# Scatters of two tiles' scaled rows issued together, every second tile

## Chip, cores and metric

One core of a Trainium2 chip runs the whole kernel. The metric is the device time of one execution in microseconds (us); the median over the runs counts. The core's engines are TensorE (PE in the profile), VectorE (DVE), ScalarE (ACT), GpSimd (POOL) and SyncE (SP).

## The reference

One layer on 4 sequences of 1024 tokens with 256 features: a pre-norm attention with 16 heads and a causal window of 64 keys, then a pre-norm mixture of 8 experts with the two best chosen per token, and a shared expert. The part around the change is the mixture:

```python
scores = sigmoid(xf @ gate_w.T + lb_bias)
topw, topi = jax.lax.top_k(scores, 2)
topw = topw / (topw.sum(-1, keepdims=True) + 1e-08)
for e in range(8):
    m = topi == e
    wmean = (topw * m).sum() / jnp.maximum(m.sum(), 1)
    y = _mlp(xf, expert_gate_w[e], expert_up_w[e], expert_down_w[e])   # silu(x g) * (x u) @ d
    out = out + jnp.where(m.any(axis=-1)[:, None], y * wmean, 0)
out = out + _mlp(x, shared_gate_w, shared_up_w, shared_down_w)
```

## The kernel before

The order of every engine's work is written out by hand, engine by engine, with semaphores between them; loops are unrolled. Each engine and each DMA queue works off its own list in order.

The kernel has three stages. In the first, attention goes over 16 groups of 256 tokens, and with it the routing; GpSimd scatters each token's normalised row, twice, into a region of its expert in `z_slots` (L498).

The second stage is the tile stage. The experts' regions are cut into 128-row tiles, 71 at most (`NTS`). SP loads the rows of each tile into one of eight slots of `zin` (L393), up to eight tiles ahead: the load of tile t waits until tile t-8 was transposed (`s_T`) and its places were taken (`s_ds`). TensorE transposes them (L884, `rows_T`), ScalarE copies the high part (L1105) and VectorE makes the low part (L1510, `rows_lo`); TensorE multiplies by gate and up (L554 within `tile_gate_up`), ScalarE applies silu (L1119), VectorE multiplies (L1516, `hidden`), TensorE transposes the hidden rows (L901), both other engines split them again (L1124, L1520), and TensorE multiplies by down (`tile_down`). ScalarE scales the result by the tile's weight into one of eight slots of `yo` (L1131, `scaled`); `yo` is the memory that the page calls vm. Three tiles are in work at a time, in the order `rows_T(t+2)`, `tile_gate_up(t+1)`, `hidden_T(t)`, `tile_down(t-1)` on TensorE, and likewise on the others.

VectorE computes for each tile the row of `y_rows` that each of its 128 rows goes to (L1527, `destinations`, into column m = t % 8 of `dest`). GpSimd, which does nothing else in this stage, waits for a tile's scaled rows (`s_y1`) and its places (`s_ds`) and then issues the indirect DMA (L539). Its landing raises `s_ysc[m]`; `scaled` and `destinations` of tile t+8 wait for that before they write the slot again.

The third stage: SP waits for all scatters (L405) and loads the rows of `y_rows` by 256 tokens (L401). GpSimd adds the two rows of each token (L547), VectorE adds the sum to the residual (L1548, `combined`). Meanwhile TensorE does what is left of the shared expert, 22 units of `gate_up` (L554) and `down` (L805); ScalarE's silu (L1080) and VectorE's product (L1378, `hidden_of`) stand between the two, VectorE's L1386 takes the result over, and SP stores the output (L414). On VectorE, `combined` and `hidden_of` stand in one list; the down product of a unit comes two units of gate and up after its own.

Of the kernel before, what the change touches and what calls it, by code (L numbers as in the profile page):

```python
# [38 lines left out]
K = 2  # L39
# [3 lines left out]
def expert_tiles(T):  # L43

    return (K * T + E * (P - 1)) // P
# [12 lines left out]
def layer(nc, x, wqkvo, wgate, bias, wffn, identity, consts, out):  # L58
    T = x.shape[0]
# [5 lines left out]
    NTS = expert_tiles(T)  # L65
# [6 lines left out]
    with ExitStack() as ctx:  # L72
        def sb(name, shape, dt=F32):
            return ctx.enter_context(nc.sbuf_tensor(name, shape, dt))

        def sem(name):
            return ctx.enter_context(nc.semaphore(name))
# [59 lines left out]
        dest = sb("dest", [P, 8], I32)  # L137
# [9 lines left out]
        yo = vm[:, :, :, :, :].rearrange("p a t h d -> p (a t h d)").rearrange("p (b c) -> p b c", b=8)  # L147
# [84 lines left out]
        s_zin, s_ysc = [sem(f"rows_loaded_{i}") for i in range(8)], [sem(f"rows_out_{i}") for i in range(8)]  # L232
# [15 lines left out]
        y_rows = nc.dram_tensor("y_rows", (K * T, D), F32, kind="Internal").ap()  # L248
        zT_dram = nc.dram_tensor("zT_scratch", (NG, P, 2 * KT * GT), F32, kind="Internal").ap()

        def wait_apart(eng, s, value):


            if not isinstance(value, int):
                value = eng.to_reg(value)
                eng.wait_ge(s_w, 16)
            eng.wait_ge(s, value)
# [18 lines left out]
        def sweep_tiles(eng, tile, begin=None):  # L276

            def eight(q):
                if begin:
                    begin(q)  # L280
                for m in range(min(8, NTS - 8 * q)):
                    tile(q, m)
            for q in range(-(-NTS // 8)):
                eight(q)

        def later(q, m, d):

            return 8 * q + m + d, q + (m + d) // 8, (m + d) % 8
# [3 lines left out]
        with nc.Block() as block:  # L292
# [125 lines left out]
            def _(eng):  # L418
# [115 lines left out]
                def rows_out(q8, m8):  # L534

                    t, q, m = later(q8, m8, 0)
                    wait_apart(eng, s_y1, t + 1)
                    wait_apart(eng, s_ds, t + 1)
                    eng.indirect_dma_start(y_rows, bass.IndirectOffsetOnAxis(ap=dest[:, m:m + 1], axis=0),  # L539
                                           yo[:, m, :], None, bounds_check=K * T - 1, oob_is_err=False  # L540
                                           ).then_inc(s_ysc[m], 16)
                sweep_tiles(eng, rows_out)

                for g in range(NG):
# [1080 lines left out]
```

## Time and profile before

| what | value |
|---|---|
| median of 3 runs | 575.45 us |
| the runs | 576.86, 575.45, 570.83 us |
| profiled execution: time, span | 575.33 us, 573.2 us |
| mean granted TensorE clock | 0.964 of full speed |
| TensorE busy | 519.2 us |
| GpSimd busy | 225.9 us |
| scatters of scaled rows (L539) | 71, from 391.4 to 522.1 us |

Times within the profile count from the start of the span of the profiled execution, which is 2.1 us shorter than that execution's time. A row of an engine says when an instruction started, how long it took, its line, what it writes and reads, how many were merged, and in brackets how long the engine sat idle before it and what ended that.

### The profile page before, as it was taken

To read this page: it belongs to the slowest core of one execution; us is meant where nothing else is said; L and a number is where in the kernel's file an instruction comes from. 1 tells how busy PE (TensorE), PEld (TensorE's weight loads), DVE (VectorE), ACT (ScalarE), POOL (GpSimd) and SP (SyncE) were. 2 spreads that over 40 slices of the span, in tenths; PEclk is the share of its full clock that TensorE was granted. 3 is DMA by queue.
4 is the path that set the end of the run, shared out by engine and by line. 5 is a ranking of instruction groups with operands and counts; after the bars stand their busy time and mean duration, and the time that the engine had idled before them with its cause. 6 is when DMAs were issued, how large, how long until landed. Compare 5 with 4: busy or idle time off the path is not lost.

```text
span 573.2 us, 16275 instructions
## 1 busy us (share of the span) xinstructions
PE 519.2 (91%) x5561; PEld 428.1 (75%) x5561; DVE 402.6 (70%) x1268; ACT 329.4 (57%) x760; POOL 225.9 (39%) x418
## 2 busy tenths in 40 slices
PE   7799999999998999999999879878988889789997
PEld 4566777777776777777777658868887878778996
DVE  6566788888888889888878666655654555553564
ACT  4567786875776777676676422316755566652111
POOL 5000112244244235424423526623654555553751
PEclk9899999998989999998999867899998999999999
DMA  6250101321321321321111123776544444435994
GB/s 203 75 185 4 39 4 39 93 77 46 99 67 48 107 85 33 95 87 39 61 69 59 50 100 129 234 239 226 154 144 127 140 138 150 138 104 166 401 398 152
DMA packets 42559, 68.84 MB, mean 120 GB/s; under 512 B 9709, under 2 KB 28656, under 8 KB 42481
## 3 DMA queue, kind: packets, MB, share of 16 engines
q1 hardware_dynamic: 33984, 43.16, 23.6%
q0 software_dynamic: 6480, 17.31, 8.6%
q10 hardware_dynamic: 2016, 7.34, 3.8%
q8 instruction: 47, 0.77, 0.6%
q14 instruction: 32, 0.25, 0.1%
HBM read 36.39 MB, written 32.06 MB: 119 GB/s over the span
## 4 chain that ended last, share of the span: by engine, by line
PE 77%; DVE 14%; issue 6%; ACT 2%; POOL 0%; ACTq 0%; DVEq 0%; POOLq 0%
PE ps L554 40%; PE ps L613 7%; PE ps L643 5%; PE ps L805 5%; DVE rmax L1180 4%; PE ps L624 3%; PE ps L652 3%; PE ps L608 2%; PE ps L884 2%; DVE stats L1159 2%; DVE xs L1213 2%; PE ps L629 2%; PE ps L565 2%; PE ps L901 2%; PE ps L658 1%
## 5 line engine op out<-in xcount | busy, mean ns | idle before, releaser
L554 PE MATMUL ps<-wF,wA 128*128 x639 | 105.6, 305 | 10.6 <-issue 6.1
L498 POOL DMA_INDIRECT z_slots<-z,slot x64 | 65.0, 1016 | 127.1 <-PE ps L613 106.8
L554 PEld LDWEIGHTS ps<-wF,wA 128*128 128x128 f32 x639 | 85.8, 191 | 19.6 <-issue 18.1
L539 POOL DMA_INDIRECT y_rows<-vm,dest x71 | 69.6, 981 | 76.1 <-DVE dest L1527 33.1
L1180 DVE TRANSPOSE_TENSOR_REDUCE rmax<-ps 128x32 f32<-128x1024 f32 x64 | 79.6, 1244 | 19.4 <-PE ps L613 18.5
L983 ACT ACTIVATE probs<-ps 128x1024 f32<-128x1024 f32 x64 | 65.6, 1025 | 32.6 <-PE ps L629 31.2
L554 PE MATMUL ps<-yT,wA 128*128 128x256 f32 x384 | 68.6, 307 | 1.5 <-DVE yT L1153 1.5
L613 PE MATMUL ps<-bd,kT 64*128 64x256 f32 x512 | 70.0, 395 | 0.0
L554 PEld LDWEIGHTS ps<-yT,wA 128*128 128x128 f32 x384 | 53.6, 197 | 4.7 <-issue 2.1
L613 PEld LDWEIGHTS ps<-bd,kT 64*128 64x128 f32 x512 | 51.9, 199 | 5.9
L1510 DVE TENSOR_TENSOR wA<-ps,wA 128x256 fp32r<-128x256 f32 x71 | 30.1, 424 | 31.2 <-ACT wA L1105 26.6
L1080 ACT ACTIVATE vt<-ps 128x256 f32<-128x256 f32 x32 | 12.3, 384 | 58.6 <-PE ps L554 58.5
L968 ACT ACTIVATE bd<-qs,cst 128x512 f32<-128x512 f32 x62 | 43.2, 725 | 0.1
L1131 ACT ACTIVATE vm<-ps,tile_w 128x256 f32<-128x256 f32 x71 | 34.3, 483 | 14.4 <-PE ps L554 12.8
L1119 ACT ACTIVATE vt<-ps 128x128 f32<-128x128 f32 x71 | 20.1, 282 | 30.8 <-PE ps L554 21.4
L1516 DVE TENSOR_TENSOR vt<-vt,ps 128x128 f32<-128x128 f32 x71 | 20.1, 284 | 23.7 <-ACT vt L1119 15.6
L805 PE MATMUL ps<-wD,vt 128*128 128x256 f32 x128 | 33.5, 389 | 0.4 <-DVE vt L1378 0.4
L554 PE MATMUL ps<-wA,yT 128*128 128x256 f32 x192 | 33.8, 302 | 0.0
L436 POOL TENSOR_TENSOR rstd<-mv,epsb 128x2 f32<-128x2 f32 x32 | 6.2, 193 | 66.2 <-DVE mv L1165 66.2
L1105 ACT CAST wA<-ps 128x256 fp32r<-128x256 f32 x71 | 26.7, 378 | 8.7 <-PE ps L884 8.4
L1185 DVE TENSOR_REDUCE negm<-ps 32x32 f32<-32x128 f32 x64 | 17.7, 277 | 18.9 <-PE ps L624 14.8
L554 PE MATMUL ps<-wA,oT 128*128 128x256 f32 x192 | 30.4, 296 | 0.3 <-DVE logits L1231 0.3
(194 smaller groups left out, 1154.2 us busy)
## 6 DMA issues: line engine op xcount, KB each, us to landing
z<-z_slots SPq DMA_DIRECT2D x71, 136.0 KB
zT_scratch<-zT SPq DMA_DIRECT2D x16, 512.0 KB
bd<-y_rows SPq DMA_DIRECT2D x8, 512.0 KB, 10.2
out<-xs SPq DMA_DIRECT2D x16, 256.0 KB, 7.8
wraw_of<-wffn SPq DMA_DIRECT2D x10, 384.0 KB
xs<-x SPq DMA_DIRECT2D x7, 512.0 KB, 3.9
wA<-zT_scratch ACTq DMA_DIRECT2D x7, 512.0 KB, 6.0
shift<-negs SPq DMA_DIRECT2D x128, 2.0 KB
```

The source lines that it names most:

```text
L498: eng.indirect_dma_start(z_slots, bass.IndirectOffsetOnAxis(ap=slot[:, c, j, t:t + 1], axis=0), z[:, c, t, :], None, bounds_check=E * REGI ...
L539: eng.indirect_dma_start(y_rows, bass.IndirectOffsetOnAxis(ap=dest[:, m:m + 1], axis=0), yo[:, m, :], None, bounds_check=K * T - 1, oob_is ...
L554: mm = eng.matmul(out, lhsT(a), rhs(b), start=start and n == 0, stop=stop and n == 2, skip_group_check=skip)
L613: mm = eng.matmul(S[n % 2][:, c, m * QH * WIN:(m + 1) * QH * WIN], kT[rows[c], par, m, n:n + 2, :].rearrange("p a c -> p (a c)"), bd[rows[ ...
L643: mm = eng.matmul(into[32 * i:32 * i + 32, r, :], v[:, par, n // 2, h, :], probs[:, n % 2, h * WIN:(h + 1) * WIN], start=True, stop=True)
L805: mm = eng.matmul(bank(2 + (g + GA) % 2)[:, t, :], hf[:, i % NU, t * P:(t + 1) * P], wD[:, e, :], start=e == 0 and t == 0, stop=e == NS - ...
L968: spread = eng.activation(bd[:, par, :, :, h, :], qs[:, :].rearrange("p (m n q) -> p m n q", m=KT, n=BPG), ACT.Copy, scale=const("quad")[: ...
L983: eng.activation(probs[:, n % 2, :], S[n % 2].rearrange("p a c -> p (a c)"), ACT.Exp, scale=HD ** -0.5).then_inc(s_P, 1)
L1105: eng.copy(z1[:, m % 2, 0, :], ps[:, 4 + m % 2, 0:D]).then_inc(s_zh, 1)
L1131: eng.activation(yo[:, m, :], ps[:, 2 + m % 2, 0:D], ACT.Copy, scale=w).then_inc(s_y1, 1)
L1180: eng.tensor_reduce(rmax[:, n % 2, 0:32], S[n % 2].rearrange("p a (c q) -> p (a c) q", q=32), AX.X, ALU.max, apply_transpose=True).then_in ...
L1510: eng.tensor_tensor(z1[:, m % 2, 1, :], ps[:, 4 + m % 2, 0:D], f(z1[:, m % 2, 0, :]), ALU.subtract).then_inc(s_zl, 1)
```

## The change

Nothing is issued on even tiles, but for the last one (tile 70). On odd tiles, and on the last, GpSimd waits for that tile's scaled rows and places, and then issues the scatters of the even tile before it and of the odd one, one after the other. As scaled rows and places are made in order of the tiles, the odd tile's waits cover the even one. Each scatter keeps its own semaphore.

```diff
@@ rows_out(q8, m8)
                     t, q, m = later(q8, m8, 0)
+                    if m % 2 == 0 and t < NTS - 1:
+                        return
                     wait_apart(eng, s_y1, t + 1)
                     wait_apart(eng, s_ds, t + 1)
-                    eng.indirect_dma_start(y_rows, bass.IndirectOffsetOnAxis(ap=dest[:, m:m + 1], axis=0),
-                                           yo[:, m, :], None, bounds_check=K * T - 1, oob_is_err=False
-                                           ).then_inc(s_ysc[m], 16)
+                    for i in range(m - m % 2, m + 1):
+                        eng.indirect_dma_start(y_rows, bass.IndirectOffsetOnAxis(ap=dest[:, i:i + 1], axis=0),
+                                               yo[:, i, :], None, bounds_check=K * T - 1, oob_is_err=False
+                                               ).then_inc(s_ysc[i], 16)
                 sweep_tiles(eng, rows_out)
```

## Rows read from the trace of the kernel before

**Rows 1.** The page: busy time of each engine, and the chain that ended last.

```profile
PE 519.2 (91%) x5561; PEld 428.1 (75%) x5561; DVE 402.6 (70%) x1268; ACT 329.4 (57%) x760; POOL 225.9 (39%) x418
...
PE 77%; DVE 14%; issue 6%; ACT 2%; POOL 0%; ACTq 0%; DVEq 0%; POOLq 0%
```

**Rows 2.** The page, costliest groups: the edited line (busy, mean ns, idle before).

```profile
L539 POOL DMA_INDIRECT y_rows<-vm,dest x71 | 69.6, 981 | 76.1 <-DVE dest L1527 33.1
```

**Rows 3.** Busy time by stretch: tile stage, then shared expert.

```profile
388.00:522.00 134.00, 115.51 (x863) 104.93 (x862) 74.80 (x283) 80.29 (x282) 69.49 (x71) 0.99 0.45 142
...
522.00:573.00 51.00, 47.77 (x330) 45.11 (x328) 28.20 (x48) 8.07 (x21) 22.14 (x17) 1.00 0.85 309
```

**Rows 4.** TensorE's waits from 391 to 522: total us, times, longest us.

```profile
PE ps L901 <- DVE vt L1516: 8.0, 8, 1.3
PE ps L554 <- issue: 6.1, 14, 1.2
PE ps L554 <- DVE wA L1510: 3.0, 6, 0.6
```

**Rows 5.** Timeline of ScalarE: scaled rows of tiles 0, 3, 4 and 16.

```profile
390.18 0.47 ACT L1131 ACTIVATE vm<-ps,tile_w 128x256 f32<-128x256 f32 x1
...
396.65 0.47 ACT L1131 ACTIVATE vm<-ps,tile_w 128x256 f32<-128x256 f32 x1 [0.59 <-PE ps L554]
398.02 0.50 ACT L1131 ACTIVATE vm<-ps,tile_w 128x256 f32<-128x256 f32 x1
...
418.01 0.50 ACT L1131 ACTIVATE vm<-ps,tile_w 128x256 f32<-128x256 f32 x1
```

**Rows 6.** Timeline of GpSimd: scatters of tiles 2 and 3.

```profile
395.93 0.98 POOL L539 DMA_INDIRECT y_rows<-vm,dest  x1 [0.41 <-issue]
397.89 0.98 POOL L539 DMA_INDIRECT y_rows<-vm,dest  x1 [0.99 <-issue]
```

**Rows 7.** Timeline of VectorE: places of tile 10.

```profile
406.78 0.27 DVE L1527 TENSOR_SCALAR dest<-z,tile_e 128x1 int32<-128x1 f32 x1
```

**Rows 8.** Timeline: scatters of tiles 66, 67, 69, 70; scaled rows; first rows load.

```profile
514.04 0.98 POOL L539 DMA_INDIRECT y_rows<-vm,dest  x1 [0.54 <-issue]
...
517.09 0.98 POOL L539 DMA_INDIRECT y_rows<-vm,dest  x1 [2.07 <-DVE dest L1527]
...
517.93 0.47 ACT L1131 ACTIVATE vm<-ps,tile_w 128x256 f32<-128x256 f32 x1 [0.18 <-PE ps L554]
...
519.67 0.98 POOL L539 DMA_INDIRECT y_rows<-vm,dest  x1 [0.30 <-issue]
519.90 0.47 ACT L1131 ACTIVATE vm<-ps,tile_w 128x256 f32<-128x256 f32 x1 [1.50 <-PE ps L554]
...
521.15 0.98 POOL L539 DMA_INDIRECT y_rows<-vm,dest  x1 [0.50 <-issue]
...
523.40 1.95 SPq L401 DMA_DIRECT2D bd<-y_rows  x4
```

**Rows 9.** Timeline of the third stage: from the first sum to the down product.

```profile
528.01 1.27 POOL L547 TENSOR_TENSOR bd<-bd 128x512 f32<-128x512 f32 x1 [5.88 <-DMA bd<-y_rows]
...
528.21 0.38 ACT L1080 ACTIVATE vt<-ps 128x256 f32<-128x256 f32 x1 [1.92 <-PE ps L554]
...
529.31 0.69 DVE L1548 TENSOR_TENSOR xs<-xs,bd 128x512 f32<-128x512 f32 x1 [1.85 <-POOL bd L547]
...
529.92 0.41 DVE L1378 TENSOR_TENSOR vt<-vt,ps 128x256 f32<-128x256 f32 x1
...
532.61 1.03 PE L805 MATMUL ps<-wD,vt 128*128 128x256 f32 x4
```

**Rows 10.** DMA queues from 391 to 522: packets, MB, share of 16 engines.

```profile
q0 software_dynamic: 3360, 8.40, 18.4%
```

**Rows 11.** Loads and transposes of z: duration ns min/median/max, first and last start.

```profile
L393 SPq DMA_DIRECT2D z<-z_slots x71: 3/294/1922, 379.9 to 504.2; - x71
...
L884 PE MATMUL ps<-identf,z x142: 270/272/421, 385.1 to 512.7; 128*128 128x128 f32 x142
```

## Prediction

> **What bounds the kernel now.** I read the page first. TensorE is busy 91% of the span and holds 77% of the chain that ended last, VectorE 14%; GpSimd, the only engine whose program is edited, holds 0% [rows 1]. The edited line L539 is 71 scatters of about 981 ns, 69.6 us of work, and GpSimd sits idle for 76.1 us before them [rows 2]. So it serves a stage that others pace. Then I cut the end of the span into its two stages [rows 3]: the 71 tiles of the routed experts (388 to 522) and the rest of the shared expert (522 to 573). In the first TensorE is busy 115.51 of 134.00 us, GpSimd 69.49. In the second TensorE is busy 47.77 of 51.00.
>
> Third view, who waits for whom in the tile stage [rows 4]: TensorE's three largest waits there are 8.0 us for the hidden product (L1516), 6.1 us for nothing shown and 3.0 us for the split rows (L1510). No scatter and no load of z stands in them. GpSimd's own idle time is put down to the scatter's inputs, above all the places (L1527) [rows 2]. Smooth pace: the scaled rows of tiles 4 and 16 start at 398.02 and 418.01 [rows 5], 12 tiles in 19.99 us, 1.67 us each. The first and last of the stage start at 390.18 and 519.90 [rows 5, 8], 129.7 us for 70 steps where the smooth pace would take 116.6; some 13 us go to stops that none of the waits above lays at GpSimd's door.
>
> **The change part by part.** Removed: 35 of the 71 pairs of waits on GpSimd (those of the even tiles but the last). Added: no work, as each tile keeps its own indirect DMA and its own completion semaphore. Moved: the 35 even scatters go behind the waits of the following odd tile.
>
> *GpSimd's own time.* Back to back, two scatters cost 0.98 + 0.30 + 0.98 = 2.26 us (the gap of 0.30 stands before the scatter at 519.67, which found its inputs ready [rows 8]). A smooth pair of tiles lasts 3.33 us, so GpSimd keeps up and stays 1.07 us idle per pair. The waits removed cost nothing that anybody waited for: price zero, covered by that idle time. Without the cover it would be a gain of at most 35 x 0.11 = 4 us of GpSimd's time (a gap of 0.41 before tile 2 [rows 6] against 0.30).
>
> *Even scatters start later.* Tile 2's scatter started at 395.93 and tile 3's at 397.89, 0.77 us after the scaled rows of tile 3 ended (396.65 + 0.47) [rows 5, 6]. Afterwards tile 2's starts at 397.89 (1.96 us later) and tile 3's at 397.89 + 1.28 = 399.17. The pair waits on the odd tile; queued behind those waits on GpSimd is nothing but the next pairs.
>
> *Who needs the buffers back.* The places and the scaled rows use eight slots, so tile 10's places wait for tile 2's scatter to have landed. How long a landing takes I read at the stage's end: the last scatter ends at 521.15 + 0.98 = 522.13 and the queue that waits for it issues the next load at 523.40 [rows 8], 1.27 us. Tile 2's then lands at 397.89 + 0.98 + 1.27 = 400.14; tile 10's places are made at 406.78 [rows 7]. Cover: 6.6 us, two whole pairs. If it were gone, VectorE would stop at L1527, and behind it the split of the next rows that TensorE needs. The loads of z wait for the places of eight tiles before; these don't move, so SP's queue isn't shifted.
>
> *The end of the stage.* This is the one place where something does slip. Before, the scatters of tiles 66, 67, 69 and 70 start at 514.04, 517.09, 519.67 and 521.15 [rows 8]. Tile 66 used to go out in the gap before 517.09; now it waits for tile 67. So the pair 66, 67 starts at 517.09 and 518.37, the pair 68, 69 at 519.65 and 520.93 (its last input ended at 518.40, ready from 519.17), and tile 70, ready at 521.15, starts at 522.21: 1.06 us late. The loads of the experts' rows (L401) follow, from 523.40 to 524.46.
>
> *Who waits for that.* Their sums on GpSimd (from 528.01), then on VectorE the first L1548 (529.31); behind it in VectorE's queue stands the hidden product L1378 at 529.92, whose ScalarE input was there at 528.21 + 0.38 = 528.59 [rows 9]. It ends at 530.33, and its down product starts on TensorE at 532.61: 2.28 us of cover, 1.22 us after the slip. So the slip is swallowed: bounds 0 and +1.06 us, and I take 0, as the queue behind it has twice the room.
>
> *Transfers.* In 391 to 522 the software queue (scatters only) took 18.4% of 16 engines [rows 10]: 0.184 x 131 / 71 = 0.34 us per engine and scatter. A pair makes it 0.68 us in one piece; GpSimd spaces them by 1.28 us, so even a pair leaves gaps. The traffic itself is unchanged. Bounds from below: bunching could also free the moments between pairs for the loads, but TensorE waits for no load now, so a gain of zero.
>
> The sum: 0 on a profiled execution of 575.33 us, whose span is 573.2. The median of the three times is 575.45, so the profiled one stands for the median: **575.4 us**.
>
> **The rivals.**
> 1. *Slip in the open (a little slower).* The late loads also run beside other traffic, and the 1.22 us left are used up. Then each further us is a us of TensorE: full exposure of the slip is +1.06, 576.4 us, or with a load that is slow by as much again 577.5. For it: the first sum waits directly for its load. Against it: the room above. Within 1% anyway.
>
> 2. *The burst holds up the loads of z (slower).* Mechanism: the rows of a tile come by SP's queue over the same 16 engines; if each load falls behind a pair of scatters it lands 0.34 us later, and once the lead of the loads is gone TensorE pays this at its transposes (L884), 35 times: 35 x 0.34 = 12 us, 587 us. It decides from the point where a load is late by its lead: the last load was issued at 504.2 and the last transposes ran at 512.7 [rows 11], 8.5 us. Against it speak this lead and TensorE's list of waits without any load. The Trainium skill, "DMA: Bandwidth & Descriptors", section on queues, rings and completion order, says that an engine alternates between the queues it has work for, packet by packet; by that rule a burst is interleaved with the load and not set ahead of it, and no run here shows the order in which the packets are taken.
>
> 3. *The stops get shorter (faster).* If the 13 us of stops come from small transfers or semaphore traffic that a steady stream of scatters disturbs, longer pauses between bursts may give back half of them: 575.4 - 6.5 = 569 us. For it: 6.1 us of TensorE's idle time has no releaser in the list. Against it: nothing ties these to scatters.
>
> 4. *Pairing saves a fixed cost per pair (the change as its words suggest).* Then scatters would shorten; but they are not on the chain, and GpSimd is idle more than half of the stage's time, so the price is 0 and the time that of the forecast. The same skill page, section on one DMA's anatomy, puts a fixed cost of about 2.0 us on each DMA of this kind; by it 35 merged ones would be an estimated 70 us of waiting less, were it on the chain. Two instructions with two semaphores remain, and the landing of 1.27 us that the trace shows is hidden by eight slots.
>
> **How the numbers follow.** The forecast, with rival 4 in it, has 0.80, rival 1 0.07, rival 2 0.06, rival 3 0.06; 0.01 is left for the rest. A difference of about 1% (5.8 us) is what a measurement of this kernel can tell from no change, as the three times lie between 570.83 and 576.86. So faster by over 1%: 0.07 (rival 3, whose 6.5 us is over the bound). Within: 0.86. Slower: 0.07 (rival 2). The range takes the spread of the times around a change of nothing, and at the upper end rival 1 with its doubled slip on the slowest of them: 570.8 to 578.5. Rivals 2 and 3 lie outside with 0.12.
>
> **What would show it in the changed profile.** The scatters of L539 stand in 35 pairs 1.28 us apart and one single, each still of about 980 ns, their idle time in 36 larger pieces. The stage lasts 130 us, and TensorE's waits in it have the same causes. The last scatter comes about 1 us later against the last scaled rows, the first L401 too, and the shared expert's steps stay gapless on TensorE. I am wrong if a wait for a load or for a scatter's landing turns up on TensorE, VectorE or ScalarE, if L1548 delays a down product, or if the number of stops changes.

## The result, and the profile after

The kernel after takes 579.59 us (median of 20 runs, 574.45 to 585.54) against 572.54 us (20 runs, 568.73 to 576.86): ratio 1.0117, 95% interval 1.0087 to 1.0146. It is slower by 1.2%, some 6.7 us; the forecast was 575.4 us and no change, with a range that ends at 578.5. The profiled execution of the kernel after took 587.46 us (span 584.1), above all of its timed runs; the losses read from it below are therefore somewhat larger than the timed ones. Behind the edit its lines stand 3 higher than before (L539 is L542, L1131 is L1134).

Page of the kernel after: busy time, chain, and three of the costliest groups (busy, mean ns | idle before, releaser).

```profile
PE 521.0 (89%) x5561; PEld 431.0 (74%) x5561; DVE 404.8 (69%) x1268; ACT 330.3 (57%) x760; POOL 225.6 (39%) x418
...
PE 68%; DVE 15%; issue 7%; DMA 3%; ACT 2%; POOL 2%; another core or an unknown queue 1%; SPq 0%; ACTq 0%; POOLq 0%; DVEq 0%
...
L542 POOL DMA_INDIRECT y_rows<-vm,dest x71 | 69.7, 982 | 89.3 <-ACT vm L1134 43.1
...
L1513 DVE TENSOR_TENSOR wA<-ps,wA 128x256 fp32r<-128x256 f32 x71 | 30.0, 424 | 31.4 <-ACT wA L1108 21.4
...
L1122 ACT ACTIVATE vt<-ps 128x128 f32<-128x128 f32 x71 | 20.0, 282 | 38.4 <-PE ps L557 33.1
```

Every engine's work is nearly what it was [rows 1, 2]: busy times differ by at most 2.9 us, and a scatter takes 982 ns for 981. What grew is idle time.

The same two stretches as before (length, busy time and count of TensorE, its weight loads, VectorE, ScalarE, GpSimd, granted clock, DMA share, GB/s), each to the end of its stage:

```profile
388.00:531.00 143.00, 117.19 (x861) 106.54 (x860) 75.56 (x282) 80.92 (x281) 69.05 (x71) 0.98 0.42 131
531.00:584.00 53.00, 48.42 (x331) 45.34 (x329) 29.60 (x48) 8.07 (x21) 22.38 (x17) 0.99 0.82 298
```

Against [rows 3] the tile stage is some 9 us longer with TensorE's busy time up by 1.7 us only. More exactly, from the first scaled rows to the last it took 129.72 us before (390.18 to 519.90) and 138.95 us after (390.09 to 529.04): 9.2 us. The rest, to the end of the span, took 53.3 us before and 55.1 us after: 1.8 us.

Where the 9.2 us are: the waits of ScalarE in the tile stage (what waited <- for what: total us, times, longest). Of the kernel before, 390 to 520:

```profile
ACT vt L1119 <- PE ps L554: 19.2, 23, 1.9
```

Of the kernel after, 390 to 529:

```profile
ACT vt L1122 <- PE ps L557: 30.8, 35, 2.7
```

The silu waits for TensorE's gate and up product 11.6 us longer. The next fence shows one such wait: the timeline of the kernel after around 409 us, TensorE, then ScalarE, then GpSimd (start, duration, engine, line, instructions, idle time before and its releaser).

```profile
408.10 0.97 PE L557 MATMUL ps<-wF,wA 128*128 x6
408.91 0.28 PE L904 MATMUL ps<-identf,vt 128*128 128x128 f32 x1
408.94 0.60 PE L557 MATMUL ps<-wF,wA 128*128 x3
409.38 0.38 PE L887 MATMUL ps<-identf,z 128*128 128x128 f32 x2
409.59 0.97 PE L557 MATMUL ps<-wF,wA 128*128 x6
412.21 0.33 PE L904 MATMUL ps<-identf,vt 128*128 128x128 f32 x1 [1.65 <-issue]
...
408.62 0.38 ACT L1108 CAST wA<-ps 128x256 fp32r<-128x256 f32 x1
411.56 0.28 ACT L1122 ACTIVATE vt<-ps 128x128 f32<-128x128 f32 x1 [2.56 <-PE ps L557]
...
406.59 0.98 POOL L542 DMA_INDIRECT y_rows<-vm,dest  x1 [1.84 <-ACT vm L1134]
407.87 0.98 POOL L542 DMA_INDIRECT y_rows<-vm,dest  x1 [0.30 <-issue]
409.42 0.98 POOL L542 DMA_INDIRECT y_rows<-vm,dest  x1 [0.56 <-issue]
410.70 0.98 POOL L542 DMA_INDIRECT y_rows<-vm,dest  x1 [0.30 <-issue]
```

The product for the silu at 411.56 is the one at 408.10, over at 409.07. TensorE went on to four further steps behind it, so as far as the trace's ends tell it had finished; but ScalarE, idle, learned of it 2.49 us late (the semaphore event of that product, the trace's record that its semaphore was raised, stands at 411.53). Then TensorE itself waits 1.65 us at its next transpose, with "issue" as the releaser, because ScalarE's and VectorE's steps in between came late. Meanwhile GpSimd makes four scatters in a row: two pairs 0.56 us apart. After such a stop the tiles that were held come close together, so two pairs stand side by side again: stops recur at tiles 6, 12, 18, 24 and on, 12 of them past tile 4 against 7 before. (A stop here is a distance of over 2.3 us between two silus. The one at tile 4 is in every kernel of this study and isn't counted.)

I take the lateness of ScalarE's start as the measure: its start minus the later of its product's end on TensorE and the end of ScalarE's work before it, for the four products of a tile, and its sum over the stage. Before it is 27.7 us, after 37.4: 9.7 us more, where the stage grew by 9.2.

### The profile page after: what moved, and what is told of

Read it like the earlier page. It is cut to its first block, busy times and chain, and to the rows that moved or that the text cites. A ratio compares the mean times of both kernels' runs of the same rounds, so it can differ in the third digit from the quotient of the medians.

```text
span 584.1 us, 16240 instructions
## 1 busy us (share of the span) xinstructions
PE 521.0 (89%) x5561; PEld 431.0 (74%) x5561; DVE 404.8 (69%) x1268; ACT 330.3 (57%) x760; POOL 225.6 (39%) x418
## 3 DMA queue, kind: packets, MB, share of 16 engines
q0 software_dynamic: 6480, 17.31, 8.4%
## 4 chain that ended last, share of the span: by engine, by line
PE 68%; DVE 15%; issue 7%; DMA 3%; ACT 2%; POOL 2%; another core or an unknown queue 1%; SPq 0%; ACTq 0%; POOLq 0%; DVEq 0%
PE ps L557 35%; PE ps L616 6%; PE ps L646 5%; PE ps L808 4%; DVE rmax L1183 3%; PE ps L627 3%; PE ps L655 3%; PE ps L611 2%; DMA bd<-y_rows 2%; DVE stats L1162 2%; PE ps L887 2%; PE ps L568 2%; DVE xs L1216 2%; PE ps L632 2%; PE ps L695 1%
## 5 line engine op out<-in xcount | busy, mean ns | idle before, releaser
L557 PE MATMUL ps<-wF,wA 128*128 x639 | 107.3, 308 | 12.8 <-DVE wA L1513 7.5
L542 POOL DMA_INDIRECT y_rows<-vm,dest x71 | 69.7, 982 | 89.3 <-ACT vm L1134 43.1
L557 PEld LDWEIGHTS ps<-wF,wA 128*128 128x128 f32 x639 | 87.4, 194 | 21.5 <-issue 20.2
L1513 DVE TENSOR_TENSOR wA<-ps,wA 128x256 fp32r<-128x256 f32 x71 | 30.0, 424 | 31.4 <-ACT wA L1108 21.4
L1134 ACT ACTIVATE vm<-ps,tile_w 128x256 f32<-128x256 f32 x71 | 34.2, 482 | 14.8 <-PE ps L557 11.3
L1519 DVE TENSOR_TENSOR vt<-vt,ps 128x128 f32<-128x128 f32 x71 | 20.2, 285 | 30.5 <-remote 11.5
L904 PE MATMUL ps<-identf,vt 128*128 128x128 f32 x71 | 20.3, 285 | 12.7 <-issue 8.5
L557 PE MATMUL ps<-wA,wF 128*128 128x256 f32 x192 | 30.0, 308 | 1.1 <-issue 1.1
```

Source lines behind the costliest of these rows:

```text
L557: mm = eng.matmul(out, lhsT(a), rhs(b), start=start and n == 0, stop=stop and n == 2, skip_group_check=skip)
L1134: eng.activation(yo[:, m, :], ps[:, 2 + m % 2, 0:D], ACT.Copy, scale=w).then_inc(s_y1, 1)
L1513: eng.tensor_tensor(z1[:, m % 2, 1, :], ps[:, 4 + m % 2, 0:D], f(z1[:, m % 2, 0, :]), ALU.subtract).then_inc(s_zl, 1)
```

## The experiments

The theories. A: scatters that crowd on GpSimd delay the news of TensorE's finished products (A1: only where no gap stands between them; A2: so many in a short time, each neighbour costs; A3: three or more in a row). N: their number alone counts. B: the late end of the stage. C: the even tiles' scatters being late, or their traffic. Ratios are to the kernel before, measured beside it on the same chip. Stages are from the scaled rows of the first tile to those of the last, in the profiled execution.

**pairs_spaced** (the kernel after)

```
                                                ).then_inc(s_ysc[i], 16)
+                        if t < NTS - 1:
+                            chain(eng.memset(idle[:, :], 0.0))   # 384 values, own semaphore awaited at once
```

> The changed kernel with a memset of about 0.4 us on GpSimd behind every scatter, so that four scatters no longer follow each other at 1.28 us. Theory A (crowding: a row of four scatters holds up TensorE's signals and ends in a stop of about 2 us every six tiles): the stops become rare, 571 to 575 us, as the kernel before. Theory B (the last scatter comes later and the third stage starts late): the memsets make the end later still, 580 to 583. Theory C (the even scatters' being late, or their traffic, costs by itself): as the changed kernel, about 579.6.

Measured: 600.66 us, ratio 1.0492 (1.0449 to 1.0536). GpSimd of this kernel:

```profile
441.22 0.98 POOL L543 DMA_INDIRECT y_rows<-vm,dest  x1 [0.78 <-POOL idle L547]
442.20 0.43 POOL L547 MEMSET idle<- 128x384 bf16 x1
443.41 0.98 POOL L543 DMA_INDIRECT y_rows<-vm,dest  x1 [0.78 <-POOL idle L547]
```

The wait for its own memset costs GpSimd 0.78 us; scatters come every 2.19 us where a tile takes 1.67. The spacer made GpSimd the bound, so the time tells nothing between the theories. The trace does: each of TensorE's 181 semaphore events on record comes within 0.02 us of its product's end, and no silu starts more than 0.04 us late. With all 71 scatters there, but at least 2.18 us apart, the delay is gone.

**singles_spaced** (the kernel before with the same memset behind each scatter)

```
                                            ).then_inc(s_ysc[m], 16)
+                    if t < NTS - 1:
+                        chain(eng.memset(idle[:, :], 0.0))
```

> The kernel before, one scatter per tile, with a memset of about 0.4 us behind each. Theory A (crowding): the seven stops of the kernel before also come from rows of scatters, and some go: 564 to 571 us. Theories B and C: no scatter is much later than before, 572 to 574.

Measured: 597.54 us, ratio 1.0447 (1.0401 to 1.0494), bound by GpSimd in the same way; none of TensorE's 164 recorded events is late here either.

**pairs_not_last**

```
-                    if m % 2 == 0 and t < NTS - 1:
+                    if m % 2 == 0 and t < 64:
-                    for i in range(m - m % 2, m + 1):
+                    for i in range(m - m % 2 if t < 64 else m, m + 1):
```

> Pairs for tiles 0 to 63, one by one from tile 64. Theory A (crowding): nearly all stops stay, 577 to 580 us. Theory B (late end): the end is that of the kernel before, 572 to 574. Theory C (late even scatters): 579.

Measured: 582.45 us, ratio 1.0188 (1.0139 to 1.0236). The loads follow the last scaled rows by 3.49 us again (3.50 before the change), but nothing is given back: Theory B falls.

**fours**

```
-                    if m % 2 == 0 and t < NTS - 1:
+                    if m % 4 < 3 and t < NTS - 1:
-                    for i in range(m - m % 2, m + 1):
+                    for i in range(m - m % 4, m + 1):
```

> Scatters issued for four tiles at once, every fourth tile. Theory A (crowding): each group is a row of four, so a stop with each of 17 groups, of up to 2 us, against ten stops in the changed kernel: 585 to 600 us. Theory B (late end): the last four wait for the last odd tile, at most 1.3 us more than the changed kernel, 580 to 581. Theory C (late scatters): half as late again, 583.

Measured: 604.20 us, ratio 1.0536 (1.0477 to 1.0595); stage 160.14 us with 28 stops. Above the price that Theory A gave, far above those of B and C. Some of it may be TensorE's clock, granted at 0.85 of full speed from 391 to 520 us of this kernel; half_pairs below shows the cost at a clock of 1.00.

**pairs_light** (the kernel after)

```
+                        if i == m and m % 2:
+                            eng.memset(idle[:, 8 * (t // 2):8 * (t // 2) + 8], 0.0)
                         eng.indirect_dma_start(...
```

> The changed kernel with one memset of 8 values a partition on GpSimd between the two scatters of a pair, with no wait behind it (it needs no semaphore), so that GpSimd has a breath between two scatters without becoming the bound as in pairs_spaced. Theory A1 (what holds TensorE's signals is scatters with no gap between them, 1.28 us apart): rows of four are broken at two of three places, most of the 12 stops of about 2 us go, 571 to 576 us. Theory A2 (it is the number of scatters in a short time, gap or none): rows of four stay within about 5.5 us, the stops stay, 578 to 583 us. Theory C (the even tiles' rows arrive later): nothing changes, 579 to 581 us.

Measured: 585.32 us, ratio 1.0185 (1.0137 to 1.0234); 11 stops. The memset of 0.13 us went into the 0.30 us that stand between two scatters anyway: their distance is 1.29 us, nearly the 1.28 of before. So nothing was spaced, and A1 wasn't tested; a memset in between doesn't break a row.

**singles_light** (the same memset behind each scatter of the kernel before)

```
                                            ).then_inc(s_ysc[m], 16)
+                    eng.memset(idle[:, 8 * t:8 * t + 8], 0.0)
```

> The kernel before with the same small memset of 8 values a partition, without a wait, behind each scatter. Theory A1 (only scatters without a gap hold TensorE's signals): the 7 stops of the kernel before become 0 to 4, 565 to 571 us, faster than before. Theory A2 (number of scatters in a short time): 571 to 575 us, 5 to 9 stops.

Measured: 578.62 us, ratio 1.0031 (0.9992 to 1.0069); 9 stops. As with pairs_light.

**singles_late**

```
-                    wait_apart(eng, s_y1, t + 1)      # kernel before
+                    wait_apart(eng, s_y1, min(t + 2, NTS))
```

> The kernel before, one scatter for each tile, but tile t's scatter waits for the scaled rows of tile t+1 (the last tile's for its own). All scatters are a tile, about 1.7 us, later than in the kernel before and later than most in the changed kernel, but never in pairs. Theory A (crowding): the stage keeps 5 to 9 stops and the time is 571 to 575 us. Theory C (lateness of the scatters makes the dest tiles, the loads or the end late): 577 to 582 us, with new waits for the scatters' landing at the dest tiles on VectorE.

Measured: 577.76 us, inside Theory C's range, but the kernel before took 576.7 beside it: ratio 0.9999 (0.9965 to 1.0034); 8 stops, no wait for a scatter's landing. All scatters a tile later cost nothing: Theory C falls, and the first half of the prediction's cover argument holds.

**pairs_dropped** (the kernel after; rows of y filled from the input in the first stage)

```
-  yo[:, i, :], None, bounds_check=K * T - 1, oob_is_err=False
+  yo[:, i, :], None, bounds_check=0, oob_is_err=False
```

> The changed kernel with the scatters' bounds set so that no row but row 0 is written: GpSimd does the same pairs of scatters and makes what it makes for them, but next to no bytes of the rows move. The rows of the selected experts, which are left out of the result so, are filled with the input instead by eight transfers in the first stage, so the time as a whole is not comparable, only the tile stage is (first scaled rows to last: 129.7 us before, 138.95 us changed). Theory A-GpSimd (what holds TensorE's signals is GpSimd's making of the scatters): stops as in the changed kernel, 10 to 14 of them, stage 135 to 142 us. Theory A-transfers (it is the 128 rows of each scatter on the DMA engines): the stops go, stage 115 to 122 us.

Measured: stage 140.76 us, 16 stops. The queue of the scatters on its page (both scattering stages; 17.31 MB in the kernels before and after):

```profile
q0 software_dynamic: 6480, 8.96, 4.9%
```

The bytes of the tile stage are gone and its stops are not. It is not the moving of rows. The queue's 6480 packets are as many as before, so their handling isn't excluded.

**Rows of three.** The traces up to here gave a rule: count the scatters with gaps of at most 0.8 us as one row. Before, 23 rows of two were followed by no stop, and 6 of 7 rows of three or four by one. In singles_late it was 0 of 22, and 7 of 8. In the kernel after all 8 rows of four had one; the other 4 of its 12 stops came behind shorter rows. Two runs break such rows.

**singles_break** (the kernel before), and the same behind each pair in **pairs_break**

```
+                    if m % 2 and t < NTS - 2:
+                        eng.wait_ge(s_pool, count[0])   # of the memset before
+                        eng.memset(idle[:, :], 0.0).then_inc(s_pool, 1)   # 640 values
+                        count[0] += 1
```

> The kernel before with one memset of 640 values a partition (some 0.7 us by the 0.44 us of 384 values) on GpSimd behind the scatter of every odd tile, its own semaphore awaited only ahead of the next one, long after it has ended. So no three scatters can stand in a row with gaps under 0.8 us. In the traces so far 23 rows of two scatters (gaps to 0.8 us) of the kernel before were followed by no stop, 6 of its 7 rows of three or four by one. Theory A3 (three scatters in a row are what holds TensorE's signals): the 7 stops past tile 4 become 0 to 2, each worth about 1.5 us (3.2 us between two silus where 1.66 is the pace), 560 to 568 us, faster than before. Rival (any work of GpSimd crowds as the scatters do, or the memset makes GpSimd the bound): 572 to 590 us.

> The changed kernel with the same memset of 640 values behind each pair, so that two pairs never stand closer than about 0.8 us. Theory A3: rows of four can't form, the 12 stops past tile 4 become 0 to 3, 560 to 569 us. Rival (pairs do it by themselves, or GpSimd becomes the bound): 577 to 595 us.

Measured: singles_break 575.90 us, ratio 0.9975 (0.9942 to 1.0008), stage 132.75 us, 8 stops; pairs_break 579.41 us, ratio 1.0013 (0.9973 to 1.0052), stage 133.76 us, 16 stops. GpSimd in pairs_break:

```profile
431.70 0.98 POOL L543 DMA_INDIRECT y_rows<-vm,dest  x1 [0.30 <-issue]
432.68 0.65 POOL L548 MEMSET idle<- 128x640 bf16 x1
433.50 0.98 POOL L543 DMA_INDIRECT y_rows<-vm,dest  x1 [0.17 <-issue]
```

A break of 0.8 us (432.68 to 433.50) behind each pair takes the loss of pairing away (1.0013 for 1.0117), but A3's gain over the kernel before doesn't come, nor do the stops fall to its 0 to 3: the longest lateness falls, from 2.52 us (kernel after) to 1.26 in pairs_break and from 1.82 (before) to 1.67 in singles_break, but the sums, 34.1 and 32.5 us, stay above the 27.7 of before. So A3 is half right: breaking a row spreads the cost, and most of it is still paid.

**half_memset** (the kernel after, rows filled as above)

```
-                    for i in range(m - m % 2, m + 1):   # two scatters, on odd tiles
+                    eng.memset(idle[:, :], 0.0).then_inc(s_ysc[e % 8], 16)   # for even tile e, 864 values
+                    if m % 2:                           # one scatter
```

> The changed kernel with the even tiles' scatters left out of the result and in the place of each a memset of 864 values a partition (about the 0.98 us of a scatter); the rows of the selected experts are filled with the input by eight transfers in the first stage, so only the tile stage is comparable (scaled rows of the first tile to those of the last, 129.7 us before and 138.95 us changed). GpSimd is as busy as in the changed kernel, with half the scatters and never two in a row. Theory A-GpSimd (making scatters, several in a row): 0 to 2 stops past tile 4, stage 114 to 122 us. Rival (GpSimd's being busy in a row, whatever it does): 9 to 14 stops, stage 133 to 142 us.

Measured: stage 105.72 us, one stop past tile 4 (at tile 27, which no_scatters has too); that is less than the 114 to 122 us expected. TensorE, ScalarE and GpSimd of half_memset at 452 us:

```profile
452.16 0.96 PE L567 MATMUL ps<-wF,wA 128*128 x6
...
453.15 0.28 ACT L1132 ACTIVATE vt<-ps 128x128 f32<-128x128 f32 x1
...
452.87 0.82 POOL L550 MEMSET idle<- 128x864 bf16 x1 [1.05 <-ACT vm L1144]
453.85 0.98 POOL L552 DMA_INDIRECT y_rows<-vm,dest  x1 [0.16 <-issue]
455.80 0.82 POOL L550 MEMSET idle<- 128x864 bf16 x1 [0.97 <-ACT vm L1144]
456.78 0.98 POOL L552 DMA_INDIRECT y_rows<-vm,dest  x1 [0.16 <-issue]
```

Here the product ends at 453.12 and its silu starts at 453.15. The stage runs from 388 to 495:

```profile
388.00:495.00 107.00, 103.56 (x840) 100.40 (x838) 75.82 (x278) 82.01 (x278) 62.64 (x70) 1.00 0.46 130
```

TensorE is busy 103.56 of 107.00 us beside a GpSimd as busy with other work as with scatters. That is the stage without the hidden cost, and the reader can set it against the 115.51 of 134.00 of [rows 3].

**half_pairs, half_fours, no_scatters**: the same number of scatters in rows of two and of four, and none.

```
half_pairs:   tiles 0, 1: memset    2, 3: scatters in a row    (of every four)
half_fours:   tiles 0 to 3: memset  4 to 7: scatters in a row  (of every eight)
no_scatters:  every tile: memset
```

> As half_memset (rows of the selected experts filled with the input in the first stage; half of the tiles' scatters left out of the result, a memset of 864 values in the place of each), but of every four tiles the first two get memsets and the last two their scatters as a pair with no gap, so the same number of scatters, in pairs. half_memset's tile stage (scaled rows of the first tile to those of the last) took 105.72 us, 1.47 us a tile, with no stop but the two that every kernel has. Theory N (only the number of scatters counts): 104 to 107 us. Theory A3 (rows count, but only from three scatters on): 104 to 108 us. Theory A2 (each neighbour costs): 109 to 116 us.

> As half_pairs, but of every eight tiles the first four get memsets and the last four their scatters in one row. Theory N (number alone): stage 104 to 107 us. Theories A2 and A3 (rows count): eight or nine stops, one behind each row, of 1.4 to 2.4 us beyond the 1.47 us of a tile each, stage 117 to 128 us.

> As half_memset, but every tile gets a memset of 864 values in place of its scatter, so that no scatter is left in the tile stage (all rows of the selected experts stay the filled ones); GpSimd is as busy as before. If a scatter that stands alone costs TensorE nothing, stage 103 to 106 us as in half_memset; if each costs some 0.4 us by itself (the 1.66 us of a tile between the stops of the kernel before less 1.47 us of half_memset, for half a scatter a tile), 88 to 96 us.

Measured (lateness as defined above, largest single one and sum over the stage):

```
              scatters, arrangement     stage us   largest   sum, us
no_scatters    0                         104.45      0.08      5.4
half_memset   35, one every 2.9 us       105.72      0.14      6.6
half_pairs    35, rows of two            119.29      1.38     20.7
half_fours    35, rows of four           134.90      1.99     30.5
before        71, as tiles are ready     129.72      1.82     27.7
after         71, pairs                  138.95      2.52     37.4
fours         71, rows of four           160.14      2.60     45.3
```

Theory N (number alone) falls: the same 35 scatters cost 1.3, 14.8 or 30.5 us over none. Part of the 30.5 may be the clock's, granted at 0.94 in half_fours and 1.00 in the other three; half_fours is above the 117 to 128 us expected. A3 falls in its strict form too, since rows of two cost 13.6 us more than lone ones, some 0.8 us a pair; A2 holds, with a pair dearer than it said. A lone scatter costs 0.04 us. Behind a row of four in half_fours (GpSimd, TensorE, ScalarE):

```profile
449.88 0.98 POOL L555 DMA_INDIRECT y_rows<-vm,dest  x1 [7.08 <-DVE dest L1543]
451.16 0.98 POOL L555 DMA_INDIRECT y_rows<-vm,dest  x1 [0.30 <-issue]
452.44 0.98 POOL L555 DMA_INDIRECT y_rows<-vm,dest  x1 [0.30 <-issue]
453.73 0.98 POOL L555 DMA_INDIRECT y_rows<-vm,dest  x1 [0.30 <-issue]
...
450.96 0.62 PE L570 MATMUL ps<-wF,wA 128*128 x3
451.42 0.38 PE L900 MATMUL ps<-identf,z 128*128 128x128 f32 x2
451.56 0.95 PE L570 MATMUL ps<-wF,wA 128*128 x6
455.90 0.97 PE L570 MATMUL ps<-wF,wA 128*128 x6 [2.68 <-DVE wA L1526]
...
453.48 0.47 ACT L1147 ACTIVATE vm<-ps,tile_w 128x256 f32<-128x256 f32 x1 [1.96 <-PE ps L570]
454.93 0.37 ACT L1121 CAST wA<-ps 128x256 fp32r<-128x256 f32 x1 [0.98 <-remote]
455.74 0.28 ACT L1135 ACTIVATE vt<-ps 128x128 f32<-128x128 f32 x1 [0.44 <-remote]
```

ScalarE takes its steps in the order of its list. First the scaling gets late news: its product of 450.96 is over at 451.58 and is taken at 453.48. Then the split: the transposes of 451.42 are over at 451.80 and are taken at 454.93. The silu behind them takes at 455.74 a product that was over at 452.51.

The events of TensorE's semaphores show more; some are missing from each trace with scatters, and those on record can all be laid to the products in the order in which these ended. In half_pairs 70 of 74 events came over 0.1 us late where the product ended within 1.6 us of the start of a pair's second scatter, 1 of 23 where it did so behind the first, and none of 154 at other times. Over all runs, of products that ended within 1.4 us of a scatter's start, 1 of 223 was told over 0.1 us late where that scatter started 1.9 to 2.8 us behind the one before, and 1137 of 1415 where it was under 1.8 us. The recorded events of ScalarE and VectorE are never more than 0.02 us behind their instructions: only TensorE's news is held.

**pairs_rows64** (the kernel after, rows filled as above)

```
-  ap=dest[:, i:i + 1]  ...  yo[:, i, :]
+  ap=dest[0:64, i:i + 1]  ...  yo[0:64, i, :]
```

> The changed kernel, all 71 scatters in the same pairs, but each writes only the first 64 of a tile's 128 rows (the other half stays filled with the input). If what holds TensorE's signals goes by the rows that GpSimd makes transfers for: the scatter itself falls to 0.5 to 0.7 us, and the stage to 104 to 115 us, 0 to 3 stops. If it goes by the scatter as an instruction, whatever its rows: 133 to 142 us, 9 to 14 stops.

Measured: stage 144.30 us, 15 stops, the longest lateness 3.33 us. Its scatters:

```profile
L548 POOL DMA_INDIRECT y_rows<-vm,dest x71 | 65.0, 915 | 98.4 <-ACT vm L1140 62.9
```

Half the rows save 7% of the scatter's time and none of the stops. The cost doesn't go by the rows. Why the longest stop is even longer stays open; TensorE's clock, granted at 0.92 in this stage, may have a part in the stage's length.

**singles_even** (the kernel before): the memset of singles_break, 384 values, behind every scatter.

```
-                    if m % 2 and t < NTS - 2:     # singles_break
+                    if t < NTS - 2:
```

> The kernel before with a memset of 384 values a partition (0.44 us) on GpSimd behind each scatter, its semaphore awaited only ahead of the next memset, so that it keeps two scatters about 1.6 us apart at least without GpSimd's waiting for itself as it did in singles_spaced (2.18 us). In the tile stages so far (half of the scatters) those 2.9 us apart cost 0.04 us each, pairs 0.78 us a pair, rows of four 3.2 us each. If a distance of 1.6 us is enough to take the cost away, the stage falls from 129.7 us to 114 to 122 us and the time to 557 to 566 us, faster than both kernels. If 1.6 us still counts as a row, the cost only moves: 571 to 582 us, same as before.

Measured: 572.94 us, ratio 0.997 (0.9931 to 1.001); stage 127.70 us, 7 stops. GpSimd's even rhythm in it:

```profile
450.17 0.98 POOL L540 DMA_INDIRECT y_rows<-vm,dest  x1 [0.17 <-issue]
451.15 0.43 POOL L545 MEMSET idle<- 128x384 bf16 x1
451.83 0.98 POOL L540 DMA_INDIRECT y_rows<-vm,dest  x1 [0.24 <-issue]
452.81 0.43 POOL L545 MEMSET idle<- 128x384 bf16 x1
453.40 0.98 POOL L540 DMA_INDIRECT y_rows<-vm,dest  x1 [0.17 <-issue]
```

At 1.6 us apart the cost only moves. With one scatter a tile and 1.47 us a tile there is no room for the 2.18 us at which it had vanished in pairs_spaced, and no version here is faster than the kernel before by more than the noise.

## Why the prediction was wrong

*What bounds the kernel.* TensorE did hold the chain, and GpSimd had idle time. But GpSimd stood off the chain only in name. Of the 129.72 us of the stage some 25 us (129.72 - 104.45) were the price of its scatters already before the change; the profile books them as ScalarE's waits for TensorE, which TensorE's own list [rows 4] doesn't hold, and no semaphore leads from GpSimd to either.

*GpSimd's own time.* **This is the step that failed**: "price zero, covered by that idle time". The pair does take 2.26 us as worked out, GpSimd does keep up, and nobody waited for the waits removed. The price lay in the arrangement: 35 pairs, with 8 rows of four where before there were 2. It measured 9.2 us of stage in the profiled execution, about 6.7 us in the timed runs, and the number of stops, a sign of being wrong that the prediction named, went from 7 to 12.

The Trainium skill, "Trainium Architecture — The Big Picture", section "What this means for kernel authors", says that the engines are independent processors, and that a matmul on TensorE doesn't block a copy on VectorE unless a semaphore stands between them. By that rule, carried over to GpSimd and TensorE, the price would be nothing, as I forecast. The durations agree (L1513 takes 424 ns a time after the change, and the same step 424 ns in half_fours and half_memset), the starts don't: up to 2.52 us late. The measurement decides.

*Even scatters start later; who needs the buffers back.* Right: no wait for a landing in either trace, and singles_late (ratio 0.9999) shows that a tile of lateness is free.

*The end of the stage.* Half wrong. I gave the last scatter 1.06 us of delay, swallowed by the shared expert. The end in the kernel after: the last scaled rows, the last two scatters, the first loads, and the down product.

```profile
529.04 0.47 ACT L1134 ACTIVATE vm<-ps,tile_w 128x256 f32<-128x256 f32 x1 [1.81 <-PE ps L557]
...
529.38 0.98 POOL L542 DMA_INDIRECT y_rows<-vm,dest  x1 [0.30 <-issue]
530.66 0.98 POOL L542 DMA_INDIRECT y_rows<-vm,dest  x1 [0.30 <-issue]
...
532.91 2.18 SPq L401 DMA_DIRECT2D bd<-y_rows  x4
...
550.22 1.13 PE L808 MATMUL ps<-wD,vt 128*128 128x256 f32 x4 [1.16 <-DVE vt L1381]
```

And two pieces of its chain (start, us, what), the first a scatter from its start to its landing:

```profile
530.66 2.10 DMA y_rows<-vm,dest
...
534.37 12.34 DMA bd<-y_rows
```

Measured from the last scaled rows, the last scatter starts 1.62 us later where it was 1.25, and the loads 3.87 where it was 3.50 [rows 8]: a slip of 0.37 us. Then a load of 12.34 us makes a sum late, and L1551 holds up L1381 and the down product for 1.16 us, which the prediction named as a sign of its being wrong. That is rival 1 in small, and beside the 9.2 us it isn't the cause: pairs_not_last undoes the slip and is no faster. The landing took 2.10 us from the scatter's start, close to the fixed cost of about 2.0 us in the Trainium skill, "DMA: Bandwidth & Descriptors", section on one DMA's anatomy.

*Transfers.* Right as far as bytes go: no load of z is waited for (rival 2 falls), and pairs_dropped keeps its stops with the bytes gone.

*Rival 3.* Its premise was right, that scatters cause the stops, and I set it aside because "nothing ties these to scatters". Its sign was wrong: bunching doesn't lengthen the pauses that matter, it makes rows. I had read [rows 4] for TensorE's waits; ScalarE's waits for TensorE, held against TensorE's own timeline, would have shown products that were over while their readers waited, behind rows of scatters.

What stays open is the path by which a row of scatters on GpSimd delays the news of TensorE's products, and whether it is the signal or the product's last write that is late; the trace shows only the event and the reader's start. The runs show that scatters close together make it (memsets of the same length don't), not bytes and not the number of rows. Whether GpSimd's own work does it or the DMA queue's handling of the packets isn't shown. In a pair the two meet: the first scatter's packets, recorded some 1.5 to 2.1 us behind its start, run while GpSimd makes the second.

## What to carry to other kernels

An indirect DMA on GpSimd can cost the engines that share no semaphore with it: look for instructions that start late behind a finished product, and put memsets of the same length in place of the scatters to see what the stage is worth without them. Don't bunch such DMAs to save waits off the critical path; lone ones 2.9 us apart cost next to nothing here, pairs 0.8 us and rows of four about 3 us each, and at 2.18 us apart none delayed the news. A stage whose busiest engine has unexplained stops isn't priced by its waits alone.

## What the runs showed of the hardware

- Scatters in a row delay ScalarE's start on TensorE's finished products by up to 1.4 us (half_pairs) to 3.3 us (pairs_rows64); without scatters the largest such delay in 71 tiles is 0.08 us.
- Only TensorE's semaphore events come late, in the order of its products, and with all 71 scatters at least 2.18 us apart (pairs_spaced) none is over 0.02 us late.
- The time of a scatter on GpSimd hardly depends on its rows: 982 ns for 128, 915 ns for 64.
- A wait of GpSimd for its own memset just issued costs it 0.78 us; a wait already met costs nothing (in pairs_break the memset behind one starts at 432.68, as the scatter ends).
- TensorE's granted clock isn't what changed: 0.99 of the full 2.4 GHz in the stage before, 0.98 after, 1.00 in half_memset. In some kernels with long stops it is lower: 0.94 in the stage of half_fours, 0.92 in that of pairs_rows64, and 0.85 in fours (391 to 520).
